# Adding a bias to dense tiles on GpSimd, in SBUF, in place of a product of ones and bias rows on TensorE

**Profiler page.** How to read it: one execution, slowest core, us unless ns; L and a number is a source line. 1 busy time by engine, 2 the same in 40 slices (tenths; PEclk the granted TensorE clock), 3 DMA queues, 4 the chain that set the end, 5 groups by cost and what they waited for, 6 DMA issues and landing times.

```text
span 1926.9 us, 32188 instructions
## 1 busy us (share of the span) xinstructions
PE 1681.3 (87%) x8504; PEld 1343.3 (70%) x8504; DVE 1551.2 (81%) x5686; ACT 1146.3 (59%) x2662; POOL 1149.5 (60%) x1214
## 2 busy tenths in 40 slices
PE   7997898999898898989888888888988888897886
PEld 4665777777777777777667666677777777676775
DVE  7788999999999999999888888888756555565664
ACT  5656888888888888888556555556632222222221
POOL 4004777777777777775344444443537777777773
PEclk9998999999999999999999999999999999999998
DMA  4236999999999999999899999999866666666663
GB/s 153 77 110 202 322 340 337 345 323 340 343 337 330 342 345 335 334 345 332 258 333 328 334 324 327 326 328 322 278 209 209 197 194 203 189 205 194 198 203 104
DMA packets 212888, 522.87 MB, mean 271 GB/s; under 512 B 40519, under 2 KB 41952, under 8 KB 212581
## 3 DMA queue, kind: packets, MB, share of 16 engines
q1 hardware_dynamic: 144309, 367.78, 56.2%
q0 software_dynamic: 53856, 127.06, 22.2%
q10 hardware_dynamic: 14544, 25.97, 4.2%
HBM read 290.08 MB, written 233.96 MB: 272 GB/s over the span
## 4 chain that ended last, share of the span: by engine, by line
PE 30%; POOL 8%; issue 7%; DMA 3%; DVE 3%; ACT 0%; DVEq 0%; SPq 0%; POOLq 0%; ACTq 0%
PE bank L1223 10%; PE pair L1239 8%; POOL out L618 4%; PE bank L1265 4%; PE bank L1212 3%; DMA out<-osb,idx_out 2%; PE bank L1268 2%; PE bank L1219 1%; POOL hd L553 1%; POOL vout L553 1%; DMA xin<-in_x 1%; POOL olo L553 1%; POOL msg L553 1%; PE bank L1253 1%; DVE osb L782 1%
## 5 line engine op out<-in xcount | busy, mean ns | idle before, releaser
L1223 PE MATMUL bank<-W,hT 128*128 128x256 f32 x3136 | 744.9, 381 | 0.0
L1223 PEld LDWEIGHTS bank<-W,hT 128*128 128x128 f32 x3136 | 598.6, 191 | 86.2
L553 POOL DMA_INDIRECT xe<-in_x,idx_ends_sb x396 | 376.3, 950 | 122.1 <-issue 116.4
L553 POOL DMA_INDIRECT msg<-states,idx_slots x254 | 242.2, 953 | 317.7 <-PE pair L1239 203.6
L1239 PE MATMUL pair<-msg,S 128*128 128x258 f32 x904 | 283.9, 396 | 58.5 <-issue 52.2
L553 POOL DMA_INDIRECT vv<-node_table,idx_tab x198 | 187.3, 946 | 206.4 <-DMA node_table<-tab 124.3
L674 DVE TENSOR_TENSOR osb<-bank,xin 128x512 f32<-128x512 f32 x392 | 269.3, 687 | 22.7 <-PE bank L1223 21.1
L686 DVE BATCH_NORM_STATS2 st<-xin 128x6 f32<-128x256 f32 x784 | 274.1, 412 | 12.3 <-DMA xin<-in_x 12.0
L1212 PE MATMUL bank<-ident,xn 128*128 128x128 f32 x1568 | 211.0, 278 | 76.6 <-ACT xn L1052 76.6
L1212 PEld LDWEIGHTS bank<-ident,xn 128*128 128x128 f32 x1568 | 174.3, 141 | 134.7 <-ACT xn L1052 127.4
L1036 ACT ACTIVATE msg<-pair 1x258 f32<-1x258 f32 x449 | 165.6, 369 | 160.1 <-PE pair L1239 147.0
(11 more groups left out here) (169 smaller groups left out, 2318.0 us busy)
## 6 DMA issues: line engine op xcount, KB each, us to landing
xin<-in_x SPq DMA_DIRECT2D x196, 512.0 KB, 6.2
out<-osb SPq DMA_DIRECT2D x196, 512.0 KB
states<-vout SPq DMA_DIRECT2D x198, 258.0 KB, 4.6
rows<-states SPq DMA_DIRECT2D x198, 258.0 KB, 3.7
states<-msg SPq DMA_DIRECT2D x99, 258.0 KB, 7.6
own_x<-xe ACTq DMA_DIRECT2D x99, 256.0 KB
xe<-own_x SPq DMA_DIRECT2D x99, 256.0 KB, 3.2
xe<-in_x,idx_ends_sb POOLq DMA_INDIRECT x396
```

The source lines that it names most:

```text
L553: pool.indirect_dma_start(out=to, out_offset=None, in_=table, in_offset=bass.IndirectOffsetOnAxis(ap=index, axis=0), bounds_check=bound, o ...
L1223: last = t.matmul(mm[k][:, j * D:(j + 1) * D], hT[:, d % 2, k, o:o + P], W123[:, c, :], start=False, stop=j == 1 and c == DC - 1)
```

**Old kernel.**

| what | value |
|---|---|
| time, median of 3 runs | 1924.61 us |
| the profiled execution's own time | 1928.65 us |
| its span | 1926.9 us |
| 1200 to 1250 us: TensorE, VectorE, ScalarE, GpSimd busy | 42.93, 40.82, 28.19, 23.17 us |
| 1200 to 1250 us: share of the DMA engines, GB/s | 0.97, 327 |
| bias products (L1219), whole span | 392, mean 380 ns |
| a bias product in the chain of waits, 1238 to 1250 us | 0.22 and 0.21 us |
| dense products (L1223) in that chain | 1.73 us for 8 |
| GpSimd's waits before the gathers of `msg` for TensorE's sums, 1050 to 1330 us | 130.3 us in 67 waits |

**Task.**

```python
h = relu(layernorm(x))                       # x: 100000 x 256, float32
# three graph convolutions: the matrix product, then sums over edges, then + b
h = gcn_layer(h, W1, b1, src, dst, n); h = gcn_layer(h, W2, b2, ...); h = gcn_layer(h, W3, b3, ...)
x = x + h
h = relu(layernorm(x))
X = zeros((256, 256)).at[src, dst].set(edge_weight)   # indices outside are dropped
x = x + h @ X
```

**Change tried.** For the 52 dense tiles that stand in steps of pass two, the bias product is left out, and the first product of each quarter starts the accumulation in its place. GpSimd adds the bias in place to the tile's `xin` (128x1024, float32), one step later in its own order, behind that step's gathers and once ScalarE has normalised the tile. VectorE's add waits for that. The bias in all partitions, `bias_all`, is made once: a product in bank 7, copied by ScalarE over `W23`, which is no longer needed.

```diff
@@ -116,6 +116,7 @@
         weights = pair[:, 0, :]
         weight_col = sb("weight_col", [P, 1])
         Wm = W[0]
+        bias_all = W23.rearrange("p c n -> p (c n)")
 
         idx_ends_sb = sb("idx_ends_sb", [P, STEPS, 4], I32)
         idx_tab = sb("idx_tab", [P, STEPS, 2], I32)
@@ -249,6 +250,7 @@
         tp_ready = sem("tp_ready")
         hT_ready = sem("hT_ready")
         mm_ready = sem("mm_ready")
+        x_biased = sem("x_biased")
         mm_used = sem("mm_used")
         S_ready = sem("S_ready")
         carry_ready = sem("carry_ready")
@@ -325,6 +327,10 @@
             steps.extend((None, None) for _ in range(GAP))
             return steps
 
+        def biased_early():
+
+            return [d for e, d in plan() if edge_pass(e) == 2 and e != -1 and is_dense(d)]
+
         def edge_pass(e):
             return 0 if e is None else e // STEPS + 1
 
@@ -340,6 +346,8 @@
         def chain_row(es, c):
 
             return es[0] if edge_pass(es[0]) == 1 else es[2] + 2 if edge_pass(es[2]) == 1 else STEPS + 2 + c % 2
+
+        EARLY = biased_early()
 
         NO_EDGES = (None,) * 5
 
@@ -568,6 +576,16 @@
                     gather(gathered(e)[:, u, :], states[0:2 * T, :] if k == 2 else states, slots[:, e % STEPS, u:u + 1],
                            gather_done(e)[0])
 
+            to_bias = []
+
+            def add_bias(d):
+
+                pool.wait_ge(s_wt, 4)
+                pool.wait_ge(xn_ready, d + 1)
+                rows = xin[:, d % SLOTS, :, :].rearrange("p (k j) d -> p k (j d)", k=2)
+                pool.tensor_tensor(rows, rows, bias_all[:, :].rearrange("p (k n) -> p k n", k=1).broadcast_to([P, 2, 2 * D]),
+                                   ALU.add).then_inc(x_biased, 1)
+
             def gather_x(e):
                 for j in range(4):
                     gather(xe[:, e % SLOTS, j, :], x, idx_ends_sb[:, e, j:j + 1], xe_ld[e % SLOTS])
@@ -606,6 +624,10 @@
                             gather_states(ahead)
                     elif e + DEEP - 1 < 3 * STEPS:
                         gather_states(e + DEEP - 1)
+                if to_bias:
+                    add_bias(to_bias.pop())
+                if d in EARLY:
+                    to_bias.append(d)
                 if edge_pass(es[4]) == 3:
                     t, p = es[4] - 2 * STEPS, es[4] % SLOTS
                     if t == 0:
@@ -671,6 +693,8 @@
             def add(d, k):
 
                 dve.wait_ge(mm_ready, 2 * d + k + 1)
+                if d in EARLY:
+                    dve.wait_ge(x_biased, EARLY.index(d) + 1)
                 v.tensor_tensor(osb[:, d % SLOTS, 2 * k:2 * k + 2, :], mm[k][:, :].rearrange("p (j d) -> p j d", j=2),
                                 xin[:, d % SLOTS, 2 * k:2 * k + 2, :], ALU.add).then_inc(mm_used, 1)
 
@@ -1121,6 +1145,9 @@
                     product123_ready()
                 if g == 3:
                     bias_rows()
+                if g == LEAD_GROUPS[0]:
+                    act.wait_ge(s_pre, 4)
+                    a.activation(bias_all[:, :], bank[7][:, :], ACT.Copy).then_inc(s_wt, 1)
                 if g in LEAD_GROUPS:
                     step(NO_EDGES, LEAD_GROUPS.index(g), LEAD_GROUPS.index(g))
             for d in range(len(LEAD_GROUPS), LEAD):
@@ -1216,12 +1243,14 @@
                 pe.wait_ge(hT_ready, 2 * d + k + 1)
 
                 pe.wait_ge(mm_used, 2 * d + 7 + k)
-                t.matmul(mm[k][:, :], ones_b[:, :], bias_rhs[:, :], start=True, stop=False)
+                early = d in EARLY
+                if not early:
+                    t.matmul(mm[k][:, :], ones_b[:, :], bias_rhs[:, :], start=True, stop=False)
                 for j in range(2):
                     for c in range(DC):
                         o = (j * DC + c) * P
                         last = t.matmul(mm[k][:, j * D:(j + 1) * D], hT[:, d % 2, k, o:o + P], W123[:, c, :],
-                                        start=False, stop=j == 1 and c == DC - 1)
+                                        start=early and c == 0, stop=c == DC - 1 and (early or j == 1))
                 last.then_inc(mm_ready, 1)
 
             def sums(e, u):
@@ -1311,6 +1340,7 @@
                     if LEAD_GROUPS.index(g) == 0:
 
                         pe.wait_ge(s_rows, 9 * 16)
+                        t.matmul(bank[7][:, :], ones_b[:, :], bias_rhs[:, :], start=True, stop=True).then_inc(s_pre, 1)
                     step(NO_EDGES, LEAD_GROUPS.index(g), LEAD_GROUPS.index(g))
             pe.wait_ge(s_hist, 1)
             pe.wait_ge(s_few, 1)
```

**Predicted.** Pass two was taken as bound by a VectorE and ScalarE loop just under TensorE, with DMA engines 0.96 busy. 1924.6 - 6 + 0.6 + 1 gave about 1920 us, 1911 to 1937 in 8 of 10 cases.

**After the run.** The edit cost 2.0% of the run time.

The kernel became slower: 1963.81 us, median of 3 runs (1960.14 to 1968.34), against 1924.61 us (1924.6 to 1928.92); ratio 1.0198, 95% interval 1.0157 to 1.0238. The profiled execution took 1963.81 us with a span of 1962.1 us (before 1928.65 and 1926.9).

A forecast was written before the change was run, and what follows sets the result against it.

The forecast's parts named there:

- TensorE isn't what limits pass two: Pass two: TensorE is late by only about 0.11 us in a period of 8.06 us; 52 tiles gain about 6 us.
- One copy in the prologue: Prologue: one copy of the bias is added, at a cost of about 0.6 us.
- The add takes 1 to 2 us: GpSimd in pass two: an add of 1024 with two inputs, estimated from a 1.44 us fill, fits its idle time.
- The gathers leave some 6 us before they are needed: GpSimd's queue, pass two: a step's second gather leaves about 1.3 us behind the add's end; few land late, costing 1 us.
- A slower end was told for an add of 3 us or more: Pass two: the add overlaps VectorE and delays most gathers, 0.4 us in each of 52 periods, 1940 us; slower has chance 0.27.

**Why the prediction was wrong.**

The prediction was 1920 us with a range of 1911 to 1937 us; measured were 1963.81 us. The main cause of the loss is the add's place in GpSimd's in-order queue. It waits for ScalarE's normalisation, takes 2.35 us, and only then the gathers of later steps leave; they land too late for the carried row. With the add moved behind one more step's gathers, and nothing else changed, the ratio to before fell from 1.0198 to 1.0071, pass two from 450.7 to 430.1 us (before: 420.1), and 19 waits for landings became none.

- *TensorE isn't what limits pass two; only about 0.11 us in a period of 8.06 us is to be won, about 6 us.* The mechanism fits the rows, the size was too high. The period fell to 7.98 us in undisturbed places of after; with no add at all it was typically 8.02 us, pass two took 420.0 us against 420.1, and the ratio was 0.9995 (0.9979 to 1.001). So none of the 6 us is shown. The 0.43 us a period that the removed products took in the chain of waits mostly became waiting for VectorE and ScalarE.
- *One copy in the prologue, 0.6 us.* Too low: tile 0's normalisation started 2.9 us later in after, and 1.8 to 3.3 us later in the seven traces with the copy, against the one trace of before. What beside the copy takes this time isn't shown.
- *The add takes 1 to 2 us, judged from a fill.* Too low: 2.35 us. A fill has no inputs to read. The Trainium skill, GPSIMD Engine Reference, section 3.1, "Elementwise — side-by-side cycle accounting", states about 2.6 cycles an element for two inputs on GpSimd at 1.2 GHz; worked out from that, an estimate of 1024 x 2.6 / 1.2 = 2.2 us, near the measured 2.35.
- *The gathers leave some 6 us before they are needed and land in 4.7 us at the median, 7.1 at most: most fit; 1 us.* This is the step that failed. In after, the second gather behind an add started at 1236.83 us, and the row's copy could have run at 1242.06 (ordinarily 0.80 us behind the start of the sums at 1241.26): 5.2 us of margin, against landings of 5.0 us at the median and 6.8 at most. Between 1000 and 1360 us 19 row copies waited for a landing, beside 43 adds: nearly every second one, not a few. And a miss was priced as a single delay. But the add waits for a normalisation that itself waits for the late row, so that no margin is won back: one turn, with a landing of 5.86 us, took 16.64 us where two periods took 16.12. A late row was also followed by a lower clock, told below.
- *A slower end was told for an add of 3 us or more, 1940 us.* Its two mechanisms, late gathers and overlap with VectorE's small operations, are the ones that struck, but at 2.35 us. (Its sum is off too: without the gain, 52 x 0.4 us on top of 1924.6 + 1.6 us is 1947.) The second mechanism was put in no sum. Where the add begins before a subtraction of 128x4 elements, VectorE stands still until it ends: in after 1.57 to 1.86 us in place of 0.17, once in each of pass two's five double steps, in which two dense tiles follow each other. These five periods took 34.9 us in after and with the add moved, 27.4 us in before, 27.5 us with no add, and 26.6 us with fills, which write only, in its place.

The last 10.0 us, which stay with the add moved, divide by these periods: 7.4 us lie in the five double steps (34.87 - 27.43), and the rest of pass two is some 2.6 us longer than in before. In that rest three periods of 9.38 to 9.65 us lose 4.2 us against 8.06, and the usual ones win 0.08 us each. The three begin at about the end of stretches in which TensorE was granted 1.2 GHz in place of 2.4; in such a stretch of after 8 transposes took 1.92 us in place of 1.04.

The clock has a part in both losses. Between tiles 132 and 184 TensorE was granted 1.2 GHz for 3.4 us in before, 30.7 us in after, 13.7 us with the add moved and 10.2 us with none. From 1000 us on, each of after's seven stretches starts 1 to 10 us behind a late row or a held subtraction, and the period that begins at about its end takes 9.37 to 9.66 us. All seven of the 128x128 `S` instructions that the add held up, 13.9 us together, lie in those periods. With no add, two such periods took 8.63 and 9.37 us with nothing held, so the 13.9 us can't simply be charged to the port. What stays open: how much of each such period is the clock's and how much the held `S`; and why cutting the add in four, behind the gathers, did not shorten the run (1.0066 against 1.0071). There the double steps gave back 2.1 us, but the usual period grew by 0.15 us; VectorE's small instructions took longer while GpSimd issued gathers, and what lengthens them is not shown.

**What to carry to other kernels.**

Before work is put on an engine for its idle time, ask what stands behind it in that engine's queue and how early that has to leave: here GpSimd's idle time was the lead of its gathers. Compare the lead that is left with the whole distribution of landings, and ask whether the new wait hangs on something that a late landing delays; then no margin is won back after a miss. Count what a stall sets off as well: here TensorE's clock fell behind late rows and held instructions. And look up which instructions of VectorE the new work on GpSimd will overlap, one by one.

**What the runs showed of the hardware.**

- An add of 128x1024 float32 in SBUF on GpSimd takes 2.35 us, four of 128x256 take 2.77 us together (0.72 us each by the trace).
- A VectorE subtraction of 128x4 elements, 0.166 us, took up to 1.86 us beside GpSimd's add and at most 0.20 us beside GpSimd's fills; `S` (128x128, float32 from uint8, 0.34 us) was held by both, up to 2.47 us by the add and up to 1.82 us by the fills. The statistics of a 128x256 tile (0.41 us), which have one input, were not held: 57 of them began during an add of after and took 0.40 to 0.42 us.
- Whether VectorE is hit depends on who starts first. The first `S` of a pair that was running when the add began kept its length, and only the second waited; an add some 0.3 us behind the end of the pair hurt nothing.
- In pass two of after TensorE's granted clock fell to 1.2 GHz, for 3.4 us at a time from 1000 us on, 1 to 10 us behind a wait of TensorE for a late row or a held subtraction. Eight transposes took 1.92 us there in place of 1.04.
